# GpSimd's step in another order: finished rows, routed rows, powers of the first norm, residual plus bias, and z times u last

## The chip, the cores and the metric

The kernel runs on one core of one Trainium2 chip. The metric is the device time in microseconds, as the median of several runs. A core has five engines with a queue each, which run side by side and wait for each other by semaphores: TensorE (PE in the profile, its weight loads PEld), VectorE (DVE), ScalarE (ACT), GpSimd (POOL) and SyncE (SP), which only issues DMAs.

## The reference

The input is x with 128 x 128 tokens of 256 channels, and a context of the same shape. A layer of linear attention with a running sum is followed by a feed-forward layer in which each token goes to one of eight experts:

```python
qp = elu((layernorm(x) @ Wq + bq)) + 1          # 16 heads
kp = elu((ctx @ Wk + bk)) + 1;  v = ctx @ Wv + bv
res[t] = (sum over s <= t of kp[s] v[s]^T) @ qp[t]
Z = cumsum(qp, axis=1)                           # over the tokens
x = x + (res / Z) @ Wo + bo
h = relu(layernorm(x) @ W1 + b1);  logits = h @ W2 + b2
e = argmax(logits)
x = x + layernorm(x) @ expert_W[e] + expert_b[e]
```

The change concerns the division by Z. ScalarE makes a first estimate u of 1/Z by a logarithm and an exponential; GpSimd multiplies z (that is Z) by u; VectorE then refines u to u (2 - z u).

## The kernel before, in words

The tokens are worked in 32 groups of four tiles of 128 tokens. The program is a pipeline of six stages: in step j (0 to 36) group j is loaded, group j-1 normalised and projected to queries ("norm"), group j-2 gets its keys and values, its running sum z and the estimate u ("project"), group j-3 its attention ("attend"), group j-4 the output projection's residual sum, the second norm and the choice of expert ("merge"), and group j-5 the place of its rows in buckets by expert ("route"). From step 9 on TensorE also multiplies four blocks of 128 finished rows by their expert's weights in each step; even steps from 8 on compute a table of which rows and which expert come next. Each engine has its program written out by hand in this order, step after step (the functions called `step`), so that an instruction that waits holds all those behind it on its engine.

GpSimd's step issues, in this order: the sum of one-hot rows (L526), the scaling of x_T by the first norm's factor (L537), the second norm's powers (L500 to L505), then z times u for the group in attention (L548), the output rows of the step before, written to HBM by four indirect DMAs (L517), x_res plus the output bias (L553), four indirect DMAs that scatter the routed group's rows into the buckets (L510), and the powers of the first norm for the group loaded next (L564, L568).

Around it: ScalarE's L674 and L676 make u at the end of the step before the attention (it signals `s_zinv`). VectorE's step holds the masks of the scores (L734), the keys (L743), the values (L756), the refinement of u (L918), the running sum (L924), the statistics of the first norm (L933, L991), the queries (L767), the experts' biases (L833), the table (L797 to L824, even steps), the attention times u (L948), the choice of expert with the one-hot comparison as its last operation (L958 to L973), the experts' products plus bias (L841, from PSUM), and, at the head of the next step, the residual sum (L858) and the places of the rows (L865, L875). TensorE's step begins with the attention's scores (L1057), for which it waits until L841 of the step before has read the banks:

```python
if slots_of(j - 1):
    pe.wait_ge(s_sums, slots_of(j - 1)[-1] + 1)
```

It ends with the output projection (L1035) and the ranks within each expert (from L1139), which wait for the one-hot rows.

Of the kernel before, what the change touches and what calls it, by code (L numbers as in the profile page):

```python
# [8 lines left out]
ALU = mybir.AluOpType  # L9
# [3 lines left out]
GT = 4  # L13


def build(nc, x, xT, ctx, wq, bq, wk, bk, wv, bv, wo, bo, w1, b1, w2, b2, we, be, out):
    TILES, P, D = x.shape
# [32 lines left out]
    WEIGHTS = 16 * 6  # L50
# [8 lines left out]
    with ExitStack() as stack:  # L59
        def sb(name, shape, dt=F32):  # L60
            return stack.enter_context(nc.sbuf_tensor(name, shape, dt))
# [4 lines left out]
        def sem(name):  # L66
            return stack.enter_context(nc.semaphore(name))
# [27 lines left out]
        bias_o = sb("bias_o", [P, D])  # L95
# [12 lines left out]
        x_res = sb("x_res", [P, 2, GT, D])  # L108
# [13 lines left out]
        z = sb("z", [P, KC * N])  # L122
        u = sb("u", [P, KC * N])
# [41 lines left out]
        s_wld = sem("s_wld")  # L165
# [6 lines left out]
        s_xr = [sem("s_xr0"), sem("s_xr1")]  # L172
# [27 lines left out]
        s_zinv = sem("s_zinv")  # L200
        s_zprod = sem("s_zprod")
# [10 lines left out]
        s_xb = sem("s_xb")  # L212
# [44 lines left out]
        def n(t, per=1, k=0):  # L257

            i, d = t
            return 2 * per * i + per * d + k  # L260
# [5 lines left out]
        def half(t):  # L266
            i, d = t
            return i + d // 2

        def slot(t):  # L270
            return t[1] % 2

        def schedule(step):
            for j in range(STEPS):
                step(j, *(((j - k) // 2, (j - k) % 2) if 0 <= j - k < NG else None for k in range(STAGES)))
# [12 lines left out]
        def slots_of(j):  # L288

            return quad_of.get(j, range(0))  # L290

        def extra_slots_of(j):

            return extra_of.get(j, range(0))
# [32 lines left out]
        def group_no(t):  # L327
            return 2 * t[0] + t[1] if isinstance(t[0], int) else NG

        def measured_in(j):  # L330

            groups = {0: [0], 1: [1, 2]}.get(j, [j + 1])
            return [(g // 2, g % 2) for g in groups if g < NG]
# [130 lines left out]
        def _(pool):  # L464
# [27 lines left out]
            def column(col):  # L492
                return col[:, :].to_broadcast((P, GT))

            def scale2(merge):
                pool.wait_ge(s_mv2, n(merge, k=1))
                if group_no(merge) >= 1:
                    pool.wait_ge(s_x2n, n(merge, 4))
                    pool.wait_ge(s_rstd2, n(merge))
                pool.tensor_tensor(ve2[:, :], row[:, slot(merge), :, MEAN + 1], column(eps_col),  # L500
                                   ALU.add).then_inc(s_ve2, 1)
                pool.wait_ge(s_ve2, n(merge, k=1))
                pool.tensor_tensor(row[:, slot(merge), :, RSTD], ve2[:, :], column(neg_half),
                                   ALU.pow).then_inc(s_rstd2, 1)
                pool.tensor_copy(row[:, slot(merge), :, TOKEN].bitcast(U32),  # L505
                                 tokens[:, bass.ds(n(merge, GT), GT)]).then_inc(s_token, 1)

            def scatter_rows(route, tiles=range(GT)):
                for t in tiles:
                    pool.indirect_dma_start(  # L510
                        buckets, bass.IndirectOffsetOnAxis(place[:, slot(route), t:t + 1], 0),
                        row[:, slot(route), t, :], None).then_inc(s_bucket[slot(route)], 16)

            def scatter(slots):
                for i in slots:
                    pool.wait_ge(s_sums, i + 1)
                    pool.indirect_dma_start(out.rearrange("t p n -> (t p) n"),  # L517
                                            bass.IndirectOffsetOnAxis(rows_of(i)[:, TOKEN:TOKEN + 1].bitcast(U32), 0),
                                            rows_of(i)[:, 0:D], None,
                                            bounds_check=TOKENS - 1, oob_is_err=False).then_inc(rows_out(i), 16)  # L520

            def step(j, load, norm, project, attend, merge, route):
                if route:
                    pool.wait_ge(s_place, n(route, k=1))
                    pool.wait_ge(s_token, n(route, k=1))
                    pool.tensor_tensor(onehots[:, :, :], onehots[:, :, :], onehot[:, :, :], ALU.add).then_inc(s_hots, 1)  # L526
                    if j == STEPS - 2:
                        scatter_rows(route, range(1))
                    if j == STEPS - 1:
                        scatter_rows(route)  # L530
                if merge and j == STEPS - 2:
                    scale2(merge)
                    scatter_rows(route, range(1, GT))
                if norm:
                    pool.wait_ge(s_xT, 16 * n(norm, k=1))
                    pool.wait_ge(s_scale, 16 * n(norm, k=1))
                    pool.tensor_tensor(x_T[:, :, :], x_T[:, :, :],  # L537
                                       scale[:, :].rearrange("p (o n) -> p o n", o=1).to_broadcast((P, KC, N)),
                                       ALU.mult).then_inc(s_xs, 1)
                if merge and j < STEPS - 2:  # L540
                    scale2(merge)
                if not attend and j < STEPS - 1:
                    scatter(extra_slots_of(j))
                if not attend and j == STEPS - 1:
                    scatter(slots_of(j - 1))
                if attend:
                    pool.wait_ge(s_zinv, n(attend, k=1))
                    pool.tensor_tensor(z[:, :], z[:, :], u[:, :], ALU.mult).then_inc(s_zprod, 1)  # L548
                    scatter(slots_of(j - 1))
                    if group_no(attend) == 0:  # L550
                        pool.wait_ge(s_wld, WEIGHTS)
                    pool.wait_ge(s_xr[slot(attend)], 16 * half(attend) + 16)
                    pool.tensor_tensor(x_res[:, slot(attend), :, :], x_res[:, slot(attend), :, :],  # L553
                                       bias_o[:, :].rearrange("p (o n) -> p o n", o=1).to_broadcast((P, GT, D)),
                                       ALU.add).then_inc(s_xb, 1)
                if route and j < STEPS - 2:
                    scatter_rows(route)
                if attend:
                    scatter(extra_slots_of(j))
                for group in measured_in(j):  # L560
                    pool.wait_ge(s_mv1, n(group, k=1))
                    if group_no(group) >= 1:
                        pool.wait_ge(s_rstd1, n(group))
                    pool.tensor_tensor(ve1[:, :], mv1[:, :, 1], column(eps_col), ALU.add).then_inc(s_ve1, 1)  # L564
                    pool.wait_ge(s_ve1, n(group, k=1))
                    if group_no(group) >= 1:
                        pool.wait_ge(s_scales, 16 * n(group))
                    pool.tensor_tensor(rstd1[:, :], ve1[:, :], column(neg_half), ALU.pow).then_inc(s_rstd1, 1)  # L568
                    if group_no(group) == 0:
                        pool.memset(qsel[:, 1, :, :, :], 0.0).then_inc(s_qzero, 1)  # L570

            schedule(step)

            scatter(slots_of(STEPS - 1))
# [783 lines left out]
```

## Time and profile before

| | us |
|---|---|
| median of 3 runs | 1082.43 (1081.66 to 1083.22) |
| the profiled execution's own time | 1081.82 |
| its span, first to last instruction | 1080.1 |
| TensorE busy | 1010.5 (94%) |
| VectorE busy | 884.4 (82%) |
| GpSimd busy | 668.6 (62%) |
| ScalarE busy | 374.4 (35%) |

Times in the profile are microseconds from the start of the span. A row of a timeline gives start, duration, engine, line of the kernel, operation, the tile written and those read, and, where the engine stood idle before it, for how long and what released it. "x4" are four instructions in a row, taken together. An instruction's duration holds the time in which it is blocked after its start. The line of a helper stands for each of its calls.

### The profile page before, as it was taken

The numbers are of one execution on the slowest core, as the hardware profiler recorded it, in microseconds if no ns is written. First come the engines' busy times: TensorE is split into PE (matmuls) and PEld (weight loads), VectorE is DVE, ScalarE is ACT, GpSimd is POOL, SyncE is SP. The second block draws the span as 40 slices with busy tenths as digits, with TensorE's granted clock in tenths as the row PEclk, the third lists the DMA queues.
The fourth block names the chain that finished last, engine by engine and source line by source line (L and its number), as shares of the span: only waits on it lengthen the run. The fifth ranks groups of instructions, "written<-read, shape, count | busy, mean of one in ns | idle before, by whom it ended". The sixth has DMA issues, their size and how long they took to land.

```text
span 1080.1 us, 37750 instructions
## 1 busy us (share of the span) xinstructions
PE 1010.5 (94%) x15784; PEld 722.5 (67%) x15784; DVE 884.4 (82%) x1924; ACT 374.4 (35%) x581; POOL 668.6 (62%) x576
## 2 busy tenths in 40 slices
PE   4789999999999999999999999999999999998873
PEld 2456666676677776766777777667777676676653
DVE  5578888888998898889888888889879888998552
ACT  1333333243333343333333333433334334332210
POOL 4343555557666666676666666766666667755665
PEclk9889999999999999999999999999999999999887
DMA  5656443435455544554555444545554445441461
GB/s 180 161 162 193 128 120 102 111 127 168 127 161 163 144 117 142 158 168 127 161 163 147 119 140 156 168 134 154 165 137 124 145 154 148 114 125 41 139 215 42
DMA packets 90920, 152.52 MB, mean 141 GB/s; under 512 B 19325, under 2 KB 57856, under 8 KB 90624
## 3 DMA queue, kind: packets, MB, share of 16 engines
q1 hardware_dynamic: 67184, 107.03, 36.5%
q0 software_dynamic: 12672, 33.84, 8.6%
q10 hardware_dynamic: 10896, 9.25, 2.7%
q8 instruction: 125, 2.05, 0.8%
q14 instruction: 43, 0.35, 0.1%
HBM read 98.20 MB, written 36.13 MB: 124 GB/s over the span
## 4 chain that ended last, share of the span: by engine, by line
PE 83%; DVE 6%; DMA 4%; issue 3%; POOL 2%; ACT 1%; SPq 0%; DVEq 0%; POOLq 0%; ACTq 0%
PE b_a L1030 26%; PE b_b L1035 19%; PE b_s L1132 9%; PE b_s L1057 6%; PE b_b L1080 5%; PE b_b L1090 5%; PE b_s L1070 3%; PE b_a L1025 3%; PE b_s L1098 2%; PE b_s L1117 2%; DVE stage L734 2%; PE b_b L1132 2%; DMA scales<-rstd 1%; DMA scale<-scales 1%; ACT x2T L652 1%
## 5 line engine op out<-in xcount | busy, mean ns | idle before, releaser
L734 DVE TENSOR_TENSOR stage<-b_s,causal 128x1024 f32<-128x1024 f32 x192 | 225.7, 1216 | 11.3 <-PE b_s L1057 5.7
L517 POOL DMA_INDIRECT out<-rows x116 | 140.9, 1214 | 36.6 <-issue 30.9
L510 POOL DMA_INDIRECT buckets<-row,place x128 | 139.9, 1093 | 34.2 <-issue 33.6
L1030 PE MATMUL b_a<-x_T,wq_sb 128*128 128x512 f32 x256 | 127.4, 621 | 11.2 <-POOL x_T L537 6.4
L1030 PE MATMUL b_a<-ctxT,wk_sb 128*128 128x512 f32 x256 | 119.9, 611 | 10.5 <-DMA bias_k<-in_L_xattn_bk 9.1
L1035 PE MATMUL b_b<-wo_sb,attT 128*128 128x256 f32 x512 | 122.6, 394 | 6.7 <-DVE attT L948 6.7
L526 POOL TENSOR_TENSOR onehots<-onehots,onehot 128x32 bf16<-128x32 bf16 x32 | 7.8, 243 | 189.2 <-DVE place L875 189.2
L1035 PE MATMUL b_b<-wv_sb,ctxT 128*128 128x256 f32 x512 | 118.9, 385 | 0.0
L553 POOL TENSOR_TENSOR x_res<-x_res,bias_o 128x1024 f32<-128x1024 f32 x32 | 106.5, 3329 | 17.9 <-DMA x_res<-in_x 17.6
L1132 PE MATMUL b_s<-we_sb,x3T 128*128 x464 | 112.4, 385 | 3.0 <-DVE rows L841 2.2
L602 ACT ACTIVATE ex<-b_a,bias_k 128x512 f32<-128x512 f32 x64 | 44.0, 687 | 203.3 <-PE b_a L1030 189.0
L1035 PEld LDWEIGHTS b_b<-wo_sb,attT 128*128 128x128 f32 x512 | 97.8, 196 | 19.7 <-DVE attT L948 6.9
L1035 PEld LDWEIGHTS b_b<-wv_sb,ctxT 128*128 128x128 f32 x512 | 94.8, 190 | 15.7 <-issue 0.5
L1132 PEld LDWEIGHTS b_s<-we_sb,x3T 128*128 128x128 f32 x464 | 85.5, 190 | 26.4 <-issue 15.1
L613 ACT ACTIVATE ex<-b_a,bias_q 128x512 f32<-128x512 f32 x64 | 44.0, 687 | 146.5 <-PE b_a L1030 146.0
L743 DVE SCALAR_TENSOR_TENSOR kp<-ex,pos 128x512 f32<-128x512 f32 x64 | 81.4, 1272 | 14.5 <-ACT pos L603 14.4
L1030 PEld LDWEIGHTS b_a<-ctxT,wk_sb 128*128 128x128 f32 x256 | 46.6, 192 | 61.7 <-issue 46.8
L537 POOL TENSOR_TENSOR x_T<-x_T,scale 128x1024 f32<-128x1024 f32 x32 | 76.6, 2394 | 17.6 <-DMA scale<-scales 17.6
L948 DVE TENSOR_TENSOR attT<-b_b,u 128x512 f32<-128x512 f32 x64 | 41.2, 685 | 53.6 <-PE b_b L1090 53.3
L1057 PEld LDWEIGHTS b_s<-qsel,kp 32*128 32x128 f32 x2048 | 63.7, 188 | 29.7 <-issue 21.6
L1080 PEld LDWEIGHTS b_b<-stage,vsel 128*32 128x32 f32 x4096 | 61.4, 110 | 32.6 <-issue 26.9
L1057 PE MATMUL b_s<-qsel,kp 32*128 32x128 f32 x2048 | 76.0, 285 | 4.8 <-DVE stage L734 4.8
(134 smaller groups left out, 1781.9 us busy)
## 6 DMA issues: line engine op xcount, KB each, us to landing
x_in<-in_x SPq DMA_DIRECT2D x32, 512.0 KB, 4.1
ctxT<-in_ctx SPq DMA_DIRECT2D x32, 512.0 KB
x_T<-in_xT SPq DMA_DIRECT2D x32, 512.0 KB, 4.7
qsel<-qp SPq DMA_DIRECT2D x256, 64.0 KB, 2.4
x_res<-in_x SPq DMA_DIRECT2D x32, 512.0 KB
rows<-buckets SPq DMA_DIRECT2D x116, 130.0 KB
scale<-scales ACTq DMA_DIRECT2D x32, 256.0 KB, 4.8
stage<-buckets SPq DMA_DIRECT2D x20, 130.0 KB, 3.7
```

What stands on the lines that cost most here:

```text
L510: pool.indirect_dma_start(buckets, bass.IndirectOffsetOnAxis(place[:, slot(route), t:t + 1], 0), row[:, slot(route), t, :], None).then_inc ...
L517: pool.indirect_dma_start(out.rearrange("t p n -> (t p) n"), bass.IndirectOffsetOnAxis(rows_of(i)[:, TOKEN:TOKEN + 1].bitcast(U32), 0), ro ...
L537: pool.tensor_tensor(x_T[:, :, :], x_T[:, :, :], scale[:, :].rearrange("p (o n) -> p o n", o=1).to_broadcast((P, KC, N)), ALU.mult).then_i ...
L553: pool.tensor_tensor(x_res[:, slot(attend), :, :], x_res[:, slot(attend), :, :], bias_o[:, :].rearrange("p (o n) -> p o n", o=1).to_broadc ...
L734: dve.tensor_tensor(dst.rearrange("p g h s q -> p g (h s) q"), b_s[:, :, 256 * t:256 * t + 256].rearrange("p g (a q) -> p g a q", q=C), ca ...
L743: dve.scalar_tensor_tensor(kp[:, slot(group), h, :], ex[:, h, :], 1.0, pos[:, h, :], ALU.min, ALU.add).then_inc(s_kp, 1)
L1030: last = pe.matmul(dst, w[:, k, P * h:P * h + P], rows[:, k, :], start=(k == 0), stop=(k == KC - 1))
L1035: last = pe.matmul(dst, lhsT[:, k, P * t:P * t + P], w[:, k, :], start=(k == 0), stop=(k == KC - 1))
L1057: last = pe.matmul(b_s[:, g, 256 * t + 128 * h:256 * t + 128 * h + 128], kp[strip(g), a, h, at:at + P], qsel[strip(g), a, h, :, at + C:at ...
L1080: pe.matmul(b_b[strip(g), t % 2, 256 * h + P * (t // 2) + C:256 * h + P * (t // 2) + P], vsel[:, d, t, RG * h + g, s, :], sc1[:, t, g, h, ...
L1090: last = pe.matmul(b_b[strip(g), odd, 256 * h + P * pair:256 * h + P * pair + C], vsel[C * odd:C * odd + C, d, 2 * pair + odd, RG * h + g, ...
L1132: last = pe.matmul(product_at(i), x3T[:, i // QUAD % 2, i % QUAD, P * k:P * k + P], we_sb[:, k, bass.ds(e, 1), :], start=(k == 0), stop=(k ...
```

## The change

GpSimd's step gets another order. z times u is taken out of the step in which its group is in attention and put at the end of the step before, where the group is in "project"; there it waits for u, which ScalarE makes in that same step. The residual plus bias goes behind the routed rows and the powers of the first norm. No instruction is added or removed, and no other engine's program changes (line numbers behind the edit are two higher in the changed kernel).

```diff
--- before.py
+++ after.py
@@ -544,15 +544,7 @@
                 if not attend and j == STEPS - 1:
                     scatter(slots_of(j - 1))
                 if attend:
-                    pool.wait_ge(s_zinv, n(attend, k=1))
-                    pool.tensor_tensor(z[:, :], z[:, :], u[:, :], ALU.mult).then_inc(s_zprod, 1)
                     scatter(slots_of(j - 1))
-                    if group_no(attend) == 0:
-                        pool.wait_ge(s_wld, WEIGHTS)
-                    pool.wait_ge(s_xr[slot(attend)], 16 * half(attend) + 16)
-                    pool.tensor_tensor(x_res[:, slot(attend), :, :], x_res[:, slot(attend), :, :],
-                                       bias_o[:, :].rearrange("p (o n) -> p o n", o=1).to_broadcast((P, GT, D)),
-                                       ALU.add).then_inc(s_xb, 1)
                 if route and j < STEPS - 2:
                     scatter_rows(route)
                 if attend:
@@ -568,6 +560,16 @@
                     pool.tensor_tensor(rstd1[:, :], ve1[:, :], column(neg_half), ALU.pow).then_inc(s_rstd1, 1)
                     if group_no(group) == 0:
                         pool.memset(qsel[:, 1, :, :, :], 0.0).then_inc(s_qzero, 1)
+                if attend:
+                    if group_no(attend) == 0:
+                        pool.wait_ge(s_wld, WEIGHTS)
+                    pool.wait_ge(s_xr[slot(attend)], 16 * half(attend) + 16)
+                    pool.tensor_tensor(x_res[:, slot(attend), :, :], x_res[:, slot(attend), :, :],
+                                       bias_o[:, :].rearrange("p (o n) -> p o n", o=1).to_broadcast((P, GT, D)),
+                                       ALU.add).then_inc(s_xb, 1)
+                if project:
+                    pool.wait_ge(s_zinv, n(project, k=1))
+                    pool.tensor_tensor(z[:, :], z[:, :], u[:, :], ALU.mult).then_inc(s_zprod, 1)
 
             schedule(step)
```

GpSimd in two steady steps (x_T, z, u, x_res and the buckets as above; ve and rstd are the powers), before:

```order
L548 TENSOR_TENSOR z<-z,u 128x1024
L517 DMA out<-rows 16384x256 x4
L553 TENSOR_TENSOR x_res<-x_res,bias_o 128x1024
L510 DMA buckets<-row,place 132224x260 x4
L564 TENSOR_TENSOR ve<-mv,eps_col 128x4
L568 TENSOR_TENSOR rstd<-ve,neg_half 128x4
L526 TENSOR_TENSOR onehots<-onehots,onehot 128x32
L537 TENSOR_TENSOR x_T<-x_T,scale 128x1024
L500 TENSOR_TENSOR ve<-row,eps_col 128x4
L503 TENSOR_TENSOR row<-ve,neg_half 128x4
L505 COPY row<-tokens 128x4
L548 TENSOR_TENSOR z<-z,u 128x1024
```

and in the changed kernel:

```order
L517 DMA out<-rows 16384x256 x4
L510 DMA buckets<-row,place 132224x260 x4
L556 TENSOR_TENSOR ve<-mv,eps_col 128x4
L560 TENSOR_TENSOR rstd<-ve,neg_half 128x4
L567 TENSOR_TENSOR x_res<-x_res,bias_o 128x1024
L572 TENSOR_TENSOR z<-z,u 128x1024
L526 TENSOR_TENSOR onehots<-onehots,onehot 128x32
L537 TENSOR_TENSOR x_T<-x_T,scale 128x1024
L500 TENSOR_TENSOR ve<-row,eps_col 128x4
L503 TENSOR_TENSOR row<-ve,neg_half 128x4
L505 COPY row<-tokens 128x4
L517 DMA out<-rows 16384x256 x4
```

The product of z and u has moved behind x_res, ahead of the next step's L526, and x_res behind the powers (L556, L560).

GpSimd at the start, steps 2 to 4, before:

```order
L564 TENSOR_TENSOR ve<-mv,eps_col 128x4
L568 TENSOR_TENSOR rstd<-ve,neg_half 128x4
L537 TENSOR_TENSOR x_T<-x_T,scale 128x1024
L548 TENSOR_TENSOR z<-z,u 128x1024
L553 TENSOR_TENSOR x_res<-x_res,bias_o 128x1024
L564 TENSOR_TENSOR ve<-mv,eps_col 128x4
L568 TENSOR_TENSOR rstd<-ve,neg_half 128x4
L537 TENSOR_TENSOR x_T<-x_T,scale 128x1024
```

and in the changed kernel:

```order
L556 TENSOR_TENSOR ve<-mv,eps_col 128x4
L560 TENSOR_TENSOR rstd<-ve,neg_half 128x4
L572 TENSOR_TENSOR z<-z,u 128x1024
L537 TENSOR_TENSOR x_T<-x_T,scale 128x1024
L556 TENSOR_TENSOR ve<-mv,eps_col 128x4
L560 TENSOR_TENSOR rstd<-ve,neg_half 128x4
L567 TENSOR_TENSOR x_res<-x_res,bias_o 128x1024
L572 TENSOR_TENSOR z<-z,u 128x1024
L537 TENSOR_TENSOR x_T<-x_T,scale 128x1024
```

The first product now stands ahead of the second x_T shown there, and the first x_res behind the powers of step 3.

GpSimd in step 34 and the head of step 35, before:

```order
L500 TENSOR_TENSOR ve<-row,eps_col 128x4
L503 TENSOR_TENSOR row<-ve,neg_half 128x4
L505 COPY row<-tokens 128x4
L548 TENSOR_TENSOR z<-z,u 128x1024
L517 DMA out<-rows 16384x256 x4
L553 TENSOR_TENSOR x_res<-x_res,bias_o 128x1024
L510 DMA buckets<-row,place 132224x260 x4
L517 DMA out<-rows 16384x256 x4
```

and in the changed kernel:

```order
L500 TENSOR_TENSOR ve<-row,eps_col 128x4
L503 TENSOR_TENSOR row<-ve,neg_half 128x4
L505 COPY row<-tokens 128x4
L517 DMA out<-rows 16384x256 x4
L510 DMA buckets<-row,place 132224x260 x4
L517 DMA out<-rows 16384x256 x4
L567 TENSOR_TENSOR x_res<-x_res,bias_o 128x1024
```

Here x_res has moved behind eight DMAs, and the product has left the step.

## Rows read from the trace of the kernel before

**Rows 1.** The page: shares of the chain; a costly group (count | busy, mean ns).

```profile
PE 83%; DVE 6%; DMA 4%; issue 3%; POOL 2%; ACT 1%; SPq 0%; DVEq 0%; POOLq 0%; ACTq 0%
...
L734 DVE TENSOR_TENSOR stage<-b_s,causal 128x1024 f32<-128x1024 f32 x192 | 225.7, 1216 | 11.3 <-PE b_s L1057 5.7
```

**Rows 2.** Timeline, step 19 into 20: start us, duration us, engine, line, tiles.

```profile
547.66 1.06 ACT L676 ACTIVATE u<-u 128x1024 f32<-128x1024 f32 x1
...
548.84 0.19 DVE L973 TENSOR_TENSOR onehot<-iota_m,first 128x32 bf16<-128x32 f32 x1
548.95 1.65 DVE L841 SCALAR_TENSOR_TENSOR rows<-b_s,rows 128x256 f32<-128x256 f32 x4
...
551.51 1.17 PE L1057 MATMUL b_s<-qsel,kp 32*128 32x128 f32 x32
...
552.60 0.19 DVE L875 TENSOR_REDUCE place<-ranked 128x4 uint32<-128x32 f32 x1
...
552.82 2.36 DVE L734 TENSOR_TENSOR stage<-b_s,causal 128x1024 f32<-128x1024 f32 x2
552.87 0.24 POOL L526 TENSOR_TENSOR onehots<-onehots,onehot 128x32 bf16<-128x32 bf16 x1 [6.11 <-DVE place L875]
...
556.24 0.95 PE L1057 MATMUL b_s<-qsel,kp 32*128 32x128 f32 x24
```

**Rows 3.** Timeline, step 19: the product beside VectorE's two L743.

```profile
526.11 0.66 DVE L743 SCALAR_TENSOR_TENSOR kp<-ex,pos 128x512 f32<-128x512 f32 x1
...
528.04 2.36 POOL L548 TENSOR_TENSOR z<-z,u 128x1024 f32<-128x1024 f32 x1
528.98 1.97 DVE L743 SCALAR_TENSOR_TENSOR kp<-ex,pos 128x512 f32<-128x512 f32 x1
```

**Rows 4.** Timeline, end of step 9.

```profile
238.81 1.06 ACT L676 ACTIVATE u<-u 128x1024 f32<-128x1024 f32 x1
...
242.91 1.17 PE L1057 MATMUL b_s<-qsel,kp 32*128 32x128 f32 x32
```

**Rows 5.** Timeline, end of step 31.

```profile
916.71 1.06 ACT L676 ACTIVATE u<-u 128x1024 f32<-128x1024 f32 x1
...
920.54 1.17 PE L1057 MATMUL b_s<-qsel,kp 32*128 32x128 f32 x32
```

**Rows 6.** Timeline, last step: GpSimd and VectorE starting almost together.

```profile
1025.83 0.24 POOL L526 TENSOR_TENSOR onehots<-onehots,onehot 128x32 bf16<-128x32 bf16 x1 [1.02 <-DVE place L875]
1025.85 0.24 DVE L799 TENSOR_TENSOR free<-whole,taken 1x8 f32<-1x8 f32 x1
```

**Rows 7.** Timeline, step 18: the table's operations and the idle time behind them.

```profile
511.46 0.15 DVE L799 TENSOR_TENSOR free<-whole,taken 1x8 f32<-1x8 f32 x1
...
514.53 0.69 DVE L948 TENSOR_TENSOR attT<-b_b,u 128x512 f32<-128x512 f32 x1 [1.11 <-PE b_b L1090]
```

**Rows 8.** Timeline, the start: steps 2 and 3.

```profile
44.35 1.06 ACT L676 ACTIVATE u<-u 128x1024 f32<-128x1024 f32 x1
...
47.16 2.34 POOL L537 TENSOR_TENSOR x_T<-x_T,scale 128x1024 f32<-128x1024 f32 x1 [3.27 <-DMA scale<-scales]
...
55.94 2.39 POOL L553 TENSOR_TENSOR x_res<-x_res,bias_o 128x1024 f32<-128x1024 f32 x1 [4.12 <-DMA x_res<-in_x]
...
56.67 2.74 DVE L918 SCALAR_TENSOR_TENSOR u<-z,u 128x1024 f32<-128x1024 f32 x1
...
64.68 0.80 PE L1035 MATMUL b_b<-wo_sb,attT 128*128 128x256 f32 x1 [5.07 <-DVE attT L948]
```

**Rows 9.** Timeline, the end: steps 34 and 35.

```profile
994.48 3.74 DVE L918 SCALAR_TENSOR_TENSOR u<-z,u 128x1024 f32<-128x1024 f32 x1
...
994.72 2.41 POOL L553 TENSOR_TENSOR x_res<-x_res,bias_o 128x1024 f32<-128x1024 f32 x1
...
1004.47 1.30 DVE L858 TENSOR_TENSOR row<-b_b,x_res 128x512 f32<-128x512 f32 x2 [1.42 <-DMA buckets<-row,place]
...
1010.20 0.69 PE L1117 MATMUL b_a<-ident,rows 128*128 128x128 f32 x2 [0.25 <-DMA rows<-buckets]
```

## The prediction

> **What bounds the kernel now.** I read the page's chain of work first: TensorE carries 83% of it, VectorE 6% [rows 1]. Then I read the timelines of one step of the loop, of the start and of the end. In the steady steps TensorE goes from instruction to instruction without a gap, and GpSimd waits 6.11 us at the head of a step for VectorE's L875 [rows 2]. So a shorter or longer GpSimd step costs nothing by itself there. What counts is (a) whom a moved GpSimd instruction blocks, since it lands beside other work of VectorE, and (b) the start and the end, where TensorE does wait.
>
> How the two engines disturb each other is in the trace. The product of z and u (L548, 2.36 us) began at 528.04; VectorE's L743, which reads two tensors in SBUF and takes 0.66 us alone, was marked as started at 528.98 and ended at 530.95, 0.55 after the product's end at 530.40 [rows 3]. L734, which reads PSUM and one tensor in SBUF, stands beside a product in every step and is not held: its 192 instructions average 1216 ns [rows 1], and two without any product beside them take 2.36 [rows 2]. So a large GpSimd operation holds off VectorE's operations with two SBUF inputs until it ends, and lets those with a PSUM input pass.
>
> **The change part by part.** Nothing is added or removed: the same 32 products, 32 residual sums, DMAs and powers are issued. z times u leaves the middle of step j+1 and goes to the end of step j.
>
> *Where it lands.* It now waits for ScalarE's second activation (L676), which in step 19 ends at 547.66 + 1.06 = 548.72. GpSimd is free then (it idles up to 552.87), and wakes about 0.08 after a release: L875 ends at 552.60 + 0.19 = 552.79, L526 starts at 552.87 [rows 2]. So the product stands at 548.80 to 551.15. Behind it in the queue wait only L526 and L537 of the next step, from 552.87 on: nothing lost on GpSimd.
>
> *Whom it meets.* At 548.84 VectorE starts L973, the one-hot comparison; both its inputs are in SBUF. If the product is first by those 0.04 us, L973 ends at about 551.22 (0.07 after the product; L743's end lay its own duration less 0.12 after, so I take 0.19 less 0.12) instead of 549.03. The four L841 behind it end 1.57 later (548.95 + 1.65 - 549.03), at 552.79. TensorE's L1057 of the next step must not overwrite the banks that L841 reads; it started at 551.51, 0.91 after the last L841 [rows 2]. With 0.05 for the signal it starts at L676's end + 0.08 + 2.35 + 0.07 + 1.57 + 0.05 = + 4.12, that is 552.84: **1.33 us late in that step**. In step 9, L676 ends at 239.87 and L1057 stood at 242.91: 1.08 late [rows 4]. In step 31: 917.77 + 4.12 - 920.54 = 1.35 [rows 5]. VectorE then has no second debt: L734 moves from 552.82 to about 555.0 and ends at 557.4, while TensorE asks for it 4.73 behind its own late L1057 (556.24 - 551.51 [rows 2]), at 557.6.
>
> *In which steps.* Rows of experts are multiplied in steps 9 to 33, 25 of them (the first is step 9 [rows 4], one of the last step 31 [rows 5]); before step 9 TensorE reaches the logits sooner and L973 comes well ahead of L676's end. Of the 25, the start of L973 lies 0.11 to 0.12 behind L676's end in 16, 0.18 to 0.44 in 8, and ahead of it in one (step 29). In the 16 the two are within 0.04 us of each other, and in the 8 the product is clearly first. Rows near to such a tie: L526 on GpSimd at 1025.83 and L799 on VectorE at 1025.85; L799 took 0.24 [rows 6] against 0.15 elsewhere [rows 7], so GpSimd won. At the end, L918 on VectorE is marked at 994.48, and x_res on GpSimd at 994.72 still went through undisturbed in 2.41 while L918 took 3.74 [rows 9]. I take it that GpSimd wins in the odd steps. The even steps also fill a table (small operations from L797 on, most with two SBUF inputs), and x_res now comes behind the powers, right into them: by my count of GpSimd's queue it starts about 21.7 us into the step and holds the table's last operations for up to 2.3 us. VectorE had 1.11 us to spare there before L948 [rows 7] and gains about 1 more because L743 is no longer held; so L948, and with it L676, comes 0 to 0.25 later and L973 slips ahead. When L973 is first, the product waits 0.2, L767 is held until the product ends, so that it ends some 0.7 later than at present, and L734's margin of 1.1 covers it: no cost. So I count eleven odd steps from 9 to 31 without 29, at 1.02 to 1.35 each: **+13.6 us**. Bounds of this term: 0 if VectorE wins every race, and 13.6 + 12 x 1.4 = 30.4 if GpSimd wins in the even steps too.
>
> Whether L841 itself (one input in PSUM, one in SBUF) would be held beside a product, no row of before shows directly; the nearest row is L734's, which is not. The Trainium skill, page "SBUF — State Buffer", section "Who interferes with whom", states that a VectorE instruction with at most one SBUF input does not contend with GpSimd, and that with two SBUF inputs it contends with a GpSimd instruction that reads SBUF. By that rule L841 runs free and only L973 and L767 can be held, which leaves the sum as it is; without it the whole block would be held whoever wins the race, and the sum would be that of the second rival below. The trace agrees with it in L743 (held, 1.97 us) and L734 (not held, 1216 ns).
>
> *The rest of the move in steady steps.* The output and bucket DMAs start 2.35 and about 6 us earlier; their readers have slack. x_res comes about 4 us later and is needed only in the next step's L858. The powers of the first norm are ready earlier, but their transfer is issued behind L676 on ScalarE's queue as before. Cost 0 each; the cover is TensorE's gapless row.
>
> *Start.* The product of group 0 ends at 44.35 + 1.06 + 0.08 + 2.35 = 47.84, so the scaling L537 starts there and not at 47.16: +0.68. x_res, which held L918 until 58.33 (L918 took 2.74, and needed 1.08 once free), now waits for the powers and comes after it: -1.53. Both stand ahead of L948, for which TensorE's L1035 waited 5.07 us [rows 8]. Sum **-0.85**; bounds -1.5 and +0.7.
>
> *End.* In step 34 the product (2.35) and x_res (2.41) no longer stand ahead of the last-but-two bucket DMAs, whose landing VectorE's L858 waited for (1.42 us) and whose rows TensorE turned until 1010.89 [rows 9]. But x_res now stands behind eight DMAs of about 1.28 each, and L858 needs it: 1007.1 instead of 1004.47, if step 33 pays its stall too. The transposes, no longer waiting for rows, then end at about 1010.4. I take **-0.5**; bounds -2.4 (no stall in step 33) and +1.
>
> Sum: -0.85 + 13.6 - 0.5 = +12.25 on the profiled execution's 1081.82 (0.61 below the median of the runs, 1082.43). On the median: **1094.7 us**, 1.1% slower.
>
> **The rivals.**
> 1. *Only the late ones lose.* In the 16 ties VectorE is first. For it speaks that a release of GpSimd by ScalarE is not in the trace and may take more than 0.08. Then five odd steps before 33 pay, at 1.1 each as in step 9, 5.5 together: with -0.85 and -0.5, +4.2: 1086.6.
> 2. *Every step pays.* The even steps are not late enough, or L841 is held as well. For it speaks the row of L918, held although marked first. +30.4 - 0.85 - 0.5 = +29: 1111.5.
> 3. *Faster.* L973 is too short to be held by more than the product's first reads (a held L799 lost only 0.09, though to a short operation). Then the start gives 0.85 and the end 2.4, because x_res and the product are gone from ahead of the bucket DMAs: 1079.2. It decides from the point where L973 stays under about 1 us in all 25 steps, since TensorE's margin before L1057 is 0.9. Against it stands L743, held to the product's very end [rows 3].
>
> **How the numbers follow.** Forecast 45%, rival 1 12%, rival 2 28%, rival 3 15%. The range leaves out rival 3 and the little above rival 2: 1085 to 1113. About 0.2% (2.2 us) is what a measurement of this kernel can tell from no change. Rival 3 gives 12% faster and 3% within; rival 1 3% within; the rest, 82%, is slower.
>
> **What would show it.** In the changed profile: GpSimd's L572 starting within 0.1 us of the end of ScalarE's second activation in the steady steps; VectorE's one-hot comparison taking 2.3 to 2.5 us instead of 0.19 in the odd steps and 0.19 in the even ones; TensorE idle 1.0 to 1.4 us before the first scores of the following step, released by L841's successor; L743 at 0.7 instead of 1.97 behind the powers of the second norm; L918 at the start 1.2 instead of 2.74. It is wrong if the comparison stays at 0.19 in all steps, if L841's line lasts over 0.5 beside the product, or if TensorE's idle time grows elsewhere.

## The result and the profile after

The changed kernel takes **1127.25 us** (median of 8 runs, 1122.91 to 1131.42) against 1083.29 (1081.65 to 1086.13) for the kernel before: a ratio of **1.0406 [1.0385, 1.0428]**, or 44 us slower. The profiled executions are 1131.03 (span 1129.31) and 1081.82 (span 1080.10). The direction was forecast; the time lies above the range.

The page of the changed kernel first (shares of the chain; costly groups with count | busy, mean ns | idle before). Lines behind the edit moved by 2: L973 is now L975, L841 L843, L1057 L1059.

```profile
PE 76%; DVE 9%; issue 7%; ACT 3%; DMA 3%; POOL 1%; DVEq 0%; POOLq 0%; ACTq 0%; SPq 0%
...
L572 POOL TENSOR_TENSOR z<-z,u 128x1024 f32<-128x1024 f32 x32 | 75.1, 2346 | 123.1 <-ACT u L678 123.0
```

Against [rows 1], TensorE's share of the chain falls from 83% to 76%, VectorE's rises from 6% to 9%, and "issue" stands at 7%. The product waits for ScalarE (123 us in all), as meant. What TensorE waits for (engine, line, what; us in all, times, longest):

```profile
PE b_s L1059 <- DVE rows L843: 24.7, 24, 1.1
PE b_b L1082 <- issue: 11.0, 12, 2.2
...
PE b_b L1037 <- DVE attT L950: 7.3, 2, 3.7
PE b_a L1141 <- DVE onehot L975: 6.8, 4, 2.0
```

The pitch of a step is the time from its first scores (L1059) to those of the next step. The spans of the two profiled executions differ by 49.2 us (the medians by 44), and by the pitches this splits as follows. Of steps 9 to 33, 24.7 us are the first line above; the other 15.1 lie almost wholly (14.4) in steps 12 to 17, 23 to 28 and 33.

| Place | Forecast | Measured |
|---|---|---|
| up to step 5 | -0.85 | +0.3 |
| steps 5 to 8 | 0 | **+11.1** (pitches 27.9, 28.0, 27.9, 31.2 to 30.1, 30.0, 31.7, 34.3) |
| steps 9 to 33, one-hot held | +13.6 (11 steps) | **+24.7** (24 steps; where nothing else is lost, a pitch of 30.7 becomes 31.7) |
| steps 9 to 33, the rest | 0 | **+15.1** (pitches up to 34.5) |
| step 34 on | -0.5 | -1.9 |

*The forecast wait.* The end of step 19 (timeline: start, us, engine, line; answers to [rows 2]):

```profile
575.55 1.06 ACT L678 ACTIVATE u<-u 128x1024 f32<-128x1024 f32 x1
...
576.68 2.35 POOL L572 TENSOR_TENSOR z<-z,u 128x1024 f32<-128x1024 f32 x1 [3.95 <-ACT u L678]
...
576.98 2.09 DVE L975 TENSOR_TENSOR onehot<-iota_m,first 128x32 bf16<-128x32 f32 x1
579.00 1.65 DVE L843 SCALAR_TENSOR_TENSOR rows<-b_s,rows 128x256 f32<-128x256 f32 x4
...
580.57 0.67 DVE L769 SCALAR_TENSOR_TENSOR qp<-ex,pos 128x512 f32<-128x512 f32 x1
...
580.70 1.17 PE L1059 MATMUL b_s<-qsel,kp 32*128 32x128 f32 x32 [0.98 <-DVE rows L843]
```

The product starts 0.07 behind the activation's end (576.61) and is 0.30 ahead of the comparison, which now ends at 579.07, 0.04 behind the product. The four L843 take 1.65 us as before, but here they come behind the product; whether they can run beside one, the experiments show. L1059 starts 4.09 behind the activation, where 4.12 was forecast.

*Steps 5 to 8.* The end of step 5:

```profile
119.92 0.38 DVE L993 BATCH_NORM_AGGREGATE mv<-st 128x2 f32<-128x6 f32 x4
...
120.39 0.55 POOL L556 TENSOR_TENSOR ve<-mv,eps_col 128x4 f32<-128x4 f32 x1 [10.19 <-DVE mv L993]
...
122.05 2.34 POOL L567 TENSOR_TENSOR x_res<-x_res,bias_o 128x1024 f32<-128x1024 f32 x1
...
122.48 1.96 DVE L965 TENSOR_TENSOR tied<-logits,top 128x32 f32<-128x32 f32 x1
...
124.45 2.34 POOL L572 TENSOR_TENSOR z<-z,u 128x1024 f32<-128x1024 f32 x1
124.48 2.36 DVE L968 TENSOR_TENSOR logits<-tied,iota_m 128x32 f32<-128x32 f32 x1
...
127.09 0.19 DVE L975 TENSOR_TENSOR onehot<-iota_m,first 128x32 bf16<-128x32 f32 x1
...
127.34 0.19 PE L1141 MATMUL b_a<-onehot,before 128*128 128x32 bf16 x1 [1.99 <-DVE onehot L975]
```

GpSimd waits for VectorE's variances (L993) with its powers (L556), so x_res and the product stand back to back on VectorE's choice of the expert: L965 and L968 take 1.96 and 2.36 instead of 0.19 each, and TensorE's L1141 waits 2.0 us for the one-hots. In step 8, the first with a table, x_res also holds the table's L819 (2.29), and TensorE's L1037 waits 3.72 for attT instead of 1.61.

*The rest of steps 9 to 33.* TensorE in step 13, then the DMA view of 367.4 to 368.5 (the engines' load in tenths over 40 slices; then the queue's packets, MB and share of the 16 engines' time):

```profile
368.65 0.42 PE L1082 MATMUL b_b<-stage,vsel 128*32 128x64 f32 x14
369.78 0.54 PE L1082 MATMUL b_b<-stage,vsel 128*32 128x64 f32 x23 [0.71 <-issue]
```

```profile
DMA  9498998994985989595919499019199409399337
...
q8 instruction: 1, 0.02, 5.4%
```

TensorE stops at 369.07 in the middle of a row of small matmuls and waits for nothing that the profile names ("issue"). From 360.0 to 367.4 the queue of SyncE's loads alone had taken 89.1% of the DMA engines' time for 2.09 MB, and no packet of the queue "instruction" had passed. The packet of that queue ran from 367.45 to 368.41; TensorE goes on 1.37 after its end. Twelve such gaps inside one line in these steps (0.5 to 2.6 us, 13.1 in all) end 1.22 to 1.45 behind the end of such a packet; the kernel before has two there, of 0.6 each, 1.36 and 1.46 behind one. The page counts 125 packets of 16 KB, for 31,568 matmuls and weight loads: one for every 253. So it looks as if TensorE had run out of instructions; an experiment below tests it. The gaps are 11.9 us more than before; the other 3 of the 15.1 are spread over many steps, and where they come from isn't shown.

### The profile page after: what moved, and what is told of

Read it like the earlier page. It is cut to its first block, busy times and chain, and to the rows that moved or that the text cites. A ratio compares the mean times of both kernels' runs of the same rounds, so it can differ in the third digit from the quotient of the medians.

```text
span 1129.3 us, 37750 instructions
## 1 busy us (share of the span) xinstructions
PE 1017.8 (90%) x15784; PEld 723.1 (64%) x15784; DVE 915.3 (81%) x1924; ACT 374.5 (33%) x581; POOL 646.8 (57%) x576
## 4 chain that ended last, share of the span: by engine, by line
PE 76%; DVE 9%; issue 7%; ACT 3%; DMA 3%; POOL 1%; DVEq 0%; POOLq 0%; ACTq 0%; SPq 0%
PE b_a L1032 26%; PE b_b L1037 15%; PE b_s L1134 9%; PE b_s L1059 6%; PE b_b L1092 4%; DVE rows L843 4%; PE b_s L1072 3%; PE b_b L1082 3%; PE b_a L1027 3%; ACT x2T L654 3%; PE b_s L1119 2%; PE b_s L1100 2%; PE b_b L1134 1%; DMA scales<-rstd 1%; DVE logits L968 1%
## 5 line engine op out<-in xcount | busy, mean ns | idle before, releaser
L510 POOL DMA_INDIRECT buckets<-row,place x128 | 171.5, 1340 | 38.0 <-issue 36.7
L572 POOL TENSOR_TENSOR z<-z,u 128x1024 f32<-128x1024 f32 x32 | 75.1, 2346 | 123.1 <-ACT u L678 123.0
L517 POOL DMA_INDIRECT out<-rows x116 | 116.5, 1004 | 34.3 <-issue 31.6
L1037 PE MATMUL b_b<-wo_sb,attT 128*128 128x256 f32 x512 | 122.7, 394 | 7.3 <-DVE attT L950 7.3
L1037 PE MATMUL b_b<-wv_sb,ctxT 128*128 128x256 f32 x512 | 118.9, 385 | 0.0
L1037 PEld LDWEIGHTS b_b<-wo_sb,attT 128*128 128x128 f32 x512 | 97.7, 196 | 20.4 <-DVE attT L950 7.5
L1037 PEld LDWEIGHTS b_b<-wv_sb,ctxT 128*128 128x128 f32 x512 | 94.8, 190 | 15.7 <-issue 0.5
L1059 PE MATMUL b_s<-qsel,kp 32*128 32x128 f32 x2048 | 76.5, 287 | 29.2 <-DVE rows L843 24.7
L1059 PEld LDWEIGHTS b_s<-qsel,kp 32*128 32x128 f32 x2048 | 64.1, 189 | 55.9 <-DVE rows L843 26.9
L950 DVE TENSOR_TENSOR attT<-b_b,u 128x512 f32<-128x512 f32 x64 | 41.2, 684 | 54.8 <-PE b_b L1092 54.6
L1082 PE MATMUL b_b<-stage,vsel 128*32 128x64 f32 x4096 | 74.3, 221 | 11.3 <-issue 11.0
L537 POOL TENSOR_TENSOR x_T<-x_T,scale 128x1024 f32<-128x1024 f32 x32 | 75.9, 2372 | 14.4 <-DMA scale<-scales 14.3
L1032 PEld LDWEIGHTS b_a<-x_T,wq_sb 128*128 128x128 f32 x256 | 44.6, 193 | 53.7 <-issue 42.3
```

The costliest lines, as they stand in the source:

```text
L510: pool.indirect_dma_start(buckets, bass.IndirectOffsetOnAxis(place[:, slot(route), t:t + 1], 0), row[:, slot(route), t, :], None).then_inc ...
L517: pool.indirect_dma_start(out.rearrange("t p n -> (t p) n"), bass.IndirectOffsetOnAxis(rows_of(i)[:, TOKEN:TOKEN + 1].bitcast(U32), 0), ro ...
L537: pool.tensor_tensor(x_T[:, :, :], x_T[:, :, :], scale[:, :].rearrange("p (o n) -> p o n", o=1).to_broadcast((P, KC, N)), ALU.mult).then_i ...
L1032: last = pe.matmul(dst, w[:, k, P * h:P * h + P], rows[:, k, :], start=(k == 0), stop=(k == KC - 1))
L1037: last = pe.matmul(dst, lhsT[:, k, P * t:P * t + P], w[:, k, :], start=(k == 0), stop=(k == KC - 1))
L1059: last = pe.matmul(b_s[:, g, 256 * t + 128 * h:256 * t + 128 * h + 128], kp[strip(g), a, h, at:at + P], qsel[strip(g), a, h, :, at + C:at ...
```

## The experiments

Three losses were to be told apart: H (the held one-hot comparison), C (the choice and the table in steps 5 to 8) and F (late instructions). Each run's ratio is to the kernel before on the same chip.

### The product alone

```diff
-   if attend: wait s_zinv(attend); z = z * u        (ahead of the output DMAs)
+   if project: wait s_zinv(project); z = z * u      (end of the step)
```

> Before, with z times u alone moved to the end of the step; x_res stays between the output and the bucket DMAs. My theory by now has three losses in the changed kernel: H, the product holds the one-hot comparison in steps 9 to 33 (24 x 1.05 = +25 us); C, in steps 5 to 8 the residual sum and the product, both behind the powers, hold the choice of the expert and the last table (+11); F, TensorE runs out of instructions because their 16 KB transfers come late (+12). Here H stays and C goes (x_res is done long before the choice). F hangs on whether VectorE's delay of some 0.9 us or the crowding of output and bucket DMAs makes the transfers late: with the first F stays. So 1083 + 25 + (0 to 12) - 1 = 1107 to 1119; the comparison takes about 2.1 us in steps 9 to 33, and TensorE waits 2.0 us for ranks in no step from 5 to 8. Rival (the loss belongs to the other moved steps): 1083 to 1090.

Measured 1118.93 (1112.72 to 1122.83), ratio 1.0317 [1.0268, 1.0366].

```profile
PE b_s L1058 <- DVE rows L842: 25.6, 25, 1.1
PE b_b L1081 <- issue: 11.2, 12, 2.0
```

Steps 5 to 8 are back at 28.0, 28.0, 27.9 and 31.1 us. The product alone makes H and F; for F it doesn't matter whether x_res stands between the output and the bucket DMAs or behind both.

### The residual sum alone

```diff
-   x_res = x_res + bias     (between the output and the bucket DMAs)
+   x_res = x_res + bias     (behind the powers)
```

> Before, with the residual sum alone moved behind the routed rows and the powers; z times u stays in the next step. My theory: H 0, F 0; of C only one held operation of the choice per step 5 to 8 (up to 2.0 us, which TensorE's late arrival at the ranks nearly covers) and the last table's held operation in step 8 (+2.1). In even steps x_res holds an operation of the table, which has about 1 to 2 us of room. So 1083 + 2 to 5 = 1085 to 1088. Rival (x_res behind the powers carries the loss by itself): 1100 or more, with the attention's transposed result late in every even step.

Measured 1078.57 (1075.83 to 1083.96), ratio **0.9967 [0.9946, 0.9989]**: 0.3% faster, with an interval that just leaves out no change, where a small loss was expected. The loss in step 8 is there (pitch 33.4 against 31.2), but two gains were left out. At the start VectorE's L919 isn't held: it takes 1.22 against 2.74 in [rows 8], and step 3 shrinks from 28.96 to 26.48 us. And VectorE's second query product (L767 before) is free of x_res, at a mean of 669 ns instead of 876. So this half of the change costs nothing on the whole. The loss of steps 5 to 7 needs both moves: their pitches are those of before here (27.8, 27.9 and 28.1) as with the product alone.

### The residual sum ahead of the powers

```diff
+   x_res = x_res + bias     (behind the routed rows, ahead of the powers)
    powers of the first norm
-   x_res = x_res + bias
    z = z * u
```

> The changed kernel, but the residual sum ahead of the powers (behind the routed rows). My theory: C goes, since GpSimd adds the residual while VectorE has not yet the variances; H and F stay: 1127 - 11 = 1116 (1113 to 1119), with the pitch of steps 5 to 8 back at 27.9 to 28.1 us and 31.2 and that of steps 18 to 22 unchanged at 31.7. Rival (the product alone makes the loss of steps 5 to 8): 1124 to 1128.

Measured 1110.63 (1100.98 to 1112.07), ratio 1.023 [1.017, 1.0289]. Steps 5 to 8 are at 27.8, 28.0, 28.1 and 31.2: C is gone, 11.0 us of pitch. The time fell by more than expected, since H fell too:

```profile
PE b_s L1058 <- DVE rows L842: 15.9, 16, 1.1
PE b_b L1081 <- issue: 12.1, 12, 1.8
```

16 waits instead of 24. Where one is missing (step 18):

```profile
521.70 4.26 DVE L834 TENSOR_TENSOR rows<-rows,bias_e 128x256 f32<-128x256 f32 x4
...
522.98 2.36 POOL L554 TENSOR_TENSOR x_res<-x_res,bias_o 128x1024 f32<-128x1024 f32 x1
...
530.81 0.19 DVE L974 TENSOR_TENSOR onehot<-iota_m,first 128x32 bf16<-128x32 f32 x1
...
531.38 2.35 POOL L571 TENSOR_TENSOR z<-z,u 128x1024 f32<-128x1024 f32 x1 [4.51 <-ACT u L677]
```

x_res holds the four L834 (4.26 us instead of 1.42 in the kernel before), the table and the attention's output come late, and with them the exponential: the comparison is done before the product starts. That is the escape which the prediction gave the even steps. With x_res here nine of the 25 steps escape, all even; in the changed kernel only step 32 does.

### The product behind the one-hot comparison

```diff
    if project:
+       if merge: wait s_hot(merge)
        wait s_zinv(project); z = z * u
```

> The changed kernel, but the product also waits for VectorE's one-hot comparison, so that it starts some 0.3 us later and never stands beside it. My theory: H goes whole (-25), since the sums of the expert rows read PSUM and one SBUF tensor and aren't held; F goes wholly or for the larger part if it came from VectorE's delay (-6 to -12); of C the held first operation stays (-8 of 11). So 1081 to 1090. Rival (the sums, too, are held beside a GpSimd product): they would end about 1.2 us later than now, 1127 to 1150. Rival on F (the crowding of DMAs makes the instructions late): 1092 to 1096, with TensorE gaps of 0.5 to 2.6 us in its L1082 as now.

Measured 1090.97 (1088.94 to 1092.57), ratio 1.0078 [1.0048, 1.0108], just above the expected range. No wait for L845 is left at the first scores, and the sums run beside the product without loss:

```profile
557.89 0.19 DVE L977 TENSOR_TENSOR onehot<-iota_m,first 128x32 bf16<-128x32 f32 x1
558.00 1.65 DVE L845 SCALAR_TENSOR_TENSOR rows<-b_s,rows 128x256 f32<-128x256 f32 x4
558.16 2.35 POOL L574 TENSOR_TENSOR z<-z,u 128x1024 f32<-128x1024 f32 x1 [4.54 <-DVE onehot L977]
559.57 1.49 DVE L771 SCALAR_TENSOR_TENSOR qp<-ex,pos 128x512 f32<-128x512 f32 x1
```

So H comes from the product's start ahead of the comparison. Of C only step 8 is left, at 35.3 us against 31.2; steps 5 to 7 are at 27.8, 27.8 and 27.9. F stays in large part, as its rival said:

```profile
PE b_b L1084 <- issue: 9.4, 13, 1.1
```

The last timeline row above may be a part of why: the product now holds L771 (1.49 instead of 0.67 us), the second factor of the queries, for whose result SyncE's next copies and loads wait.

### The comparison with one input in PSUM

```diff
-   tensor_reduce(first, logits, min);  onehot = (iota_m8 == first)
+   tensor_reduce(b_s[:, 0, 64:68], logits, min);  onehot = (iota_m8 == b_s[:, 0, 64:68])
```

> The changed kernel, but the least expert number is reduced into PSUM, so that the one-hot comparison has one SBUF input instead of two; GpSimd's order and starts stay. If the hold comes from two SBUF inputs, the comparison takes about 0.2 us beside the product, the sums of the rows run free, and the 24 waits of about 1.05 us go: 1127 - 25 = 1102 (1098 to 1106), with the waits for ranks in steps 5 to 8 (their held operations keep two SBUF inputs) and TensorE's gaps for instructions left. Rival (any small VectorE operation beside a large GpSimd one is held, or the comparison waits for something else): 1125 to 1129 and 2.1 us for the comparison as now.

Measured 1094.99 (1093.05 to 1099.81), ratio 1.0126 [1.0082, 1.0169].

```profile
560.09 2.36 POOL L572 TENSOR_TENSOR z<-z,u 128x1024 f32<-128x1024 f32 x1 [3.95 <-ACT u L678]
...
560.40 0.19 DVE L975 TENSOR_TENSOR onehot<-iota_m,b_s 128x32 bf16<-128x32 f32 x1
560.50 1.65 DVE L843 SCALAR_TENSOR_TENSOR rows<-b_s,rows 128x256 f32<-128x256 f32 x4
```

GpSimd's order is that of the changed kernel and the product still starts 0.3 ahead, yet the comparison takes 0.19. So the cause of H is the two inputs in SBUF. The Trainium skill, page "SBUF — State Buffer", section "Who interferes with whom", states that a VectorE instruction with at most one SBUF input, outside the 2-port modes, does not contend with GpSimd; this run agrees, 0.19 against 2.09. The sums (L843), with one input in PSUM, run beside the product at 1.65 here as they do in the fourth experiment. The time is 3 us below the expected range; F shrank as well, while C stayed:

```profile
PE b_b L1082 <- issue: 7.1, 13, 1.0
...
PE b_a L1141 <- DVE onehot L975: 6.8, 4, 2.0
```

### The residual input loaded a step earlier

```diff
    SyncE, step j:  x_in, ctxT
-   load x_res of attend
    rows of experts, x_T
+   load x_res of project (the next step's attend)
    copies into qsel
```

> The changed kernel, but SyncE issues each load of x_res (512 KB) behind the load of x_T of the step before, out of the burst of four loads (about 2 MB in 8 us) behind which TensorE's 16 KB instruction transfers land late. If the burst delays them, TensorE's gaps of 0.5 to 2.6 us in L1082 go, and nothing else: 1127 - 12 = 1115 (1112 to 1118). Rival (the gaps come from the GpSimd DMAs alone or from something other than the transfers): gaps as now, 1124 to 1129.

Measured 1116.82 (1112.43 to 1118.55), ratio 1.0329 [1.0296, 1.0362]: F goes, H and C stay.

```profile
PE b_s L1059 <- DVE rows L843: 23.6, 23, 1.1
...
PE b_a L1141 <- DVE onehot L975: 6.0, 3, 2.0
...
PE b_b L1082 <- issue: 1.9, 3, 1.4
```

So TensorE's gaps do come from late instruction packets behind SyncE's burst of loads: with 512 KB less in it the packets pass earlier (last table row below) and the gaps are gone.

### A filler in the product's old place

```diff
    if attend:
+       six fills of a [128, 256] scratch tensor, one after the other
        output DMAs
```

> The kernel with the product behind the one-hot comparison, with six small fills of a scratch tensor (some 2.4 us of GpSimd, 1 KB a partition) where the product used to stand, ahead of the output DMAs. If the output DMAs' earlier start in the burst of loads makes TensorE's instructions late, TensorE's gaps in L1082 (9.5 us over eleven steps) go: 1091 - 9 = 1082 (1079 to 1086). Rival (the instructions are late for another reason, such as the place of the bucket DMAs): 1089 to 1093, with gaps as before.

Measured 1089.10 (1086.87 to 1091.03), ratio 1.0065 [1.0039, 1.0092]; its base is the fourth experiment (1090.97).

```profile
PE b_b L1090 <- issue: 5.9, 10, 1.1
```

The time lies in the rival's range and only 1.9 us below the base, but the gaps shrank, to 5.9 us from 9.4: the truth is between the two expectations. The table puts the runs together, worked out from the traces. Its times are medians over steps 9 to 30, in us behind the step's first scores: SyncE's first load, GpSimd's first output DMA, and the start of the first instruction packet later than 10 us. The last column is the sum of TensorE's "issue" gaps over 0.25 us in these steps.

| Kernel | loads issued | first output DMA | instruction packet | gaps |
|---|---|---|---|---|
| before | 4.98 | 9.84 | 13.17 | 0.6 |
| residual alone | 4.97 | 9.84 | 13.28 | 1.2 |
| filler | 5.80 | 10.70 | 13.96 | 6.2 |
| one input in PSUM | 5.51 | 7.74 | 14.07 | 6.1 |
| product behind the one-hot | 5.80 | 8.32 | 14.34 | 8.5 |
| changed | 5.74 | 8.25 | 14.58 | 10.9 |
| changed, x_res loaded earlier | 5.73 | 8.25 | 12.92 | 0.4 |

The later the packet, the more gaps, nearly without exception. Two things can make it late: the loads start 0.8 later against TensorE, behind VectorE's late query product, and the output DMAs start 1.6 earlier, inside the burst. The filler takes back only the second, and the gaps fall from 8.5 to 6.2 us. That the first does the rest is argued and not shown: no run has early outputs with early loads.

### A mixed order

The residual sum behind the powers, but ahead of them in step 8. The last product was also meant to go to the end of the step before, behind the one-hot comparison. The edit doesn't do that: its condition names step 34, and the last group is in "project" in step 33. So all 32 products stand at their old place (L549 in this kernel; the last at 983.50 us, in step 34).

> Before, with the residual sum behind the powers in every step but step 8 (there ahead of them), and the product at its old place but in the last step that has one, where it stands at the end of the step before, behind the one-hot comparison. My theory: the gain of the residual sum alone (1078.6), less the held table operation of step 8 (2.2), less about 3 at the end, where the bucket DMAs no longer stand behind the product: 1073 to 1076. Rival (the end's gain needs the product late in all steps, or step 8's loss comes back later): 1077 to 1080.

Measured **1075.49** (1073.97 to 1078.28), ratio **0.9939 [0.9911, 0.9966]**: 0.6% faster than the kernel before. The pitch of step 8 is 31.4 us, against 33.4 with the residual alone, as expected. That the time lies in the expected range is partly luck, as the 3 us foreseen for the end belonged to the product that didn't move: 1078.6 less the 2.0 of step 8 is 1076.6, and the median lies 1.1 below it, within the spread of the runs. Step 34 on, where this program is that of the residual alone, takes 98.0 us in one profiled execution and 99.5 in the other; so a difference of 1.5 us at the end tells nothing.

### The mixed order with the earlier load

> The mixed order (residual sum behind the powers but in step 8, product at its old place but the last one) with x_res loaded one step earlier, behind the load of x_T. My theory: the two gaps for instructions left there go (1.2 us), and the first groups no longer share their loads with x_res (1 to 2 us at the start): 1075.5 - 3 = 1071 to 1074. Rival (the load at the end of a step now collides with another transfer that is waited for, such as x_T or the scales): 1075 to 1080.

Here too every product stands at its old place.

Measured 1075.04 (1072.57 to 1076.90), ratio 0.9927 [0.9908, 0.9945]: not told apart from the last, and above the 1071 to 1074 that was expected. The gaps inside steps 9 to 30 are gone (0.0), but the first scores of step 4 stand at 72.0 us instead of 69.3, and step 34 on takes 99.9 us instead of 98.0.

### All three losses mended

The changed kernel with the product behind the one-hot comparison, x_res ahead of the powers in step 8, and the earlier load of x_res.

> The changed order with all three losses mended and the product still last: it waits for the one-hot comparison (H), the residual sum stands ahead of the powers in step 8 (C), and x_res is loaded one step earlier, out of the burst (F). If the three terms add up to the loss, it is 1091 - 3.9 (step 8) - 9 (gaps) - 1 (start) = 1077 (1074 to 1080), at or below the kernel before. Rival (the terms overlap, or the late product has another cost): 1083 to 1090.

Measured 1077.42 (1074.50 to 1079.18), ratio 0.9948 [0.993, 0.9967], as expected. The chain:

```profile
PE 85%; DVE 3%; ACT 3%; DMA 3%; issue 3%; POOL 1%; POOLq 0%; ACTq 0%; DVEq 0%; SPq 0%
```

The three mends take back 49.8 us of the changed kernel's 1127.25: the whole loss of 44, and 6 more.

## Why the prediction was right and wrong

**Right.** The held comparison and its price: the product 0.07 behind the activation, the comparison held to its end, TensorE late by 0.97 to 1.09 (1.02 to 1.35 forecast), L745 at a mean of 0.67 instead of 1.32, L920 at 1.22. That the sums (L843) aren't held beside a product, the fourth and fifth experiments show. The rival "faster" fell: the comparison is held to the product's end. At the start TensorE's wait for attT in step 3 fell from 5.07 to 3.54, the 1.53 that was forecast, and its wait for L537 rose by 1.0 instead of 0.68; but the kernels' first scores of step 3 lie anywhere between 41.2 and 45.0 us, so the sum of -0.85 can't be judged. At the end the -1.9 lies within its bounds (-2.4, +1), but with differences of 1.5 between equal programs there it proves little.

**Wrong: "so L948, and with it L676, comes 0 to 0.25 later and L973 slips ahead".** This was to free the even steps. GpSimd wins in all 13 odd steps from 9 to 33 (12.8 us) and in 11 of the 12 even ones as well (11.9 us, forecast at 0), so that the term is 24.7 instead of 13.6. The near ties, 0.11 to 0.12 in the kernel before, weren't ties after: the comparison starts 0.37 to 0.38 behind the activation in most steps. In the kernel before, the last early sums (L1090) took about 1.08 us where they take 0.86 in the changed one, and attT followed 0.30 behind them instead of 0.04; so the activation is now earlier against the logits. The same 0.37 to 0.38 stands with the residual alone and with the product alone, where GpSimd's work beside the early sums has moved too; what of it lengthened them was not separated. The prediction took the distances of before as those of after. A delay that would have beaten 0.11 doesn't beat 0.37, as step 18 shows:

```profile
538.62 2.34 POOL L567 TENSOR_TENSOR x_res<-x_res,bias_o 128x1024 f32<-128x1024 f32 x1
538.69 2.30 DVE L819 SCALAR_TENSOR_TENSOR jumped<-slot_no,taken,jumped 1x8 f32<-1x8 f32 x1
...
541.37 1.27 DVE L950 TENSOR_TENSOR attT<-b_b,u 128x512 f32<-128x512 f32 x2
...
544.95 2.35 POOL L572 TENSOR_TENSOR z<-z,u 128x1024 f32<-128x1024 f32 x1 [3.99 <-ACT u L678]
545.16 2.18 DVE L975 TENSOR_TENSOR onehot<-iota_m,first 128x32 bf16<-128x32 f32 x1
```

x_res holds the table as foretold (L819, 2.30 us), attT starts right behind the table, about 0.15 us late, and yet the comparison comes 0.21 behind the product. The second rival, every step pays, was nearer in this part (30.4 for the held steps).

**Wrong: the steps before 9 at nothing.** The prediction asked only whether the comparison meets the product there. It didn't follow the powers, which now stand ahead of x_res and the product and wait for L993, until 120.39 in step 5. That costs 11.1 us; the third experiment takes them away.

**Wrong: "The output and bucket DMAs start 2.35 and about 6 us earlier; their readers have slack … Cost 0 each".** The readers had slack. A third party hadn't: TensorE's own instructions, whose packets pass through the same DMA engines. The gaps are 13.1 us, 11.9 more than before, and with the sixth experiment's earlier load the time falls by 10.4. Likewise "L734's margin of 1.1 covers it: no cost" for a late query product: L734 was covered, and SyncE's copies and loads behind that product start 0.8 later; what this adds isn't settled. "TensorE's gapless row" was named as cover, but a row without gaps isn't a margin. The last of the prediction's own signs of being wrong, idle time of TensorE growing elsewhere, is what these two parts show.

## What to carry to other kernels

A race that stands within 0.1 us in the trace of before says nothing of after when the change also moves work ahead of either runner: price both outcomes in every step, and work out how each runner's own start shifts. For a moved instruction, list whom it holds, who waits behind it in its queue, and which transfers start at another time; a long unrolled program has one more user of the DMA engines, its instruction stream. Where GpSimd held a small VectorE operation with two SBUF inputs, putting one small operand into PSUM ended the hold here. And before an edit's time is read, its trace should show the instruction at the place that was meant.

## What the runs showed of the hardware

*Late instructions.* In steps 9 to 33 TensorE stood still twelve times for 0.5 to 2.6 us until 1.22 to 1.45 us after a 16 KB packet of the queue "instruction", behind some 2 MB of loads. The Trainium skill, page "Runtime: NRT & Kernel Launch", section "Instruction fetch mechanics", says that the engine fetches blocks of 16 KiB ahead through a DMA queue of its own and that the cost is mostly hidden. In the kernel before that holds but for two gaps of 0.6; in the changed kernel it doesn't, at 13.1 us.

*Between the product and the comparison, who starts first wins, down to 0.02 us.* With the product alone, step 18:

```profile
534.30 2.35 POOL L571 TENSOR_TENSOR z<-z,u 128x1024 f32<-128x1024 f32 x1 [3.13 <-ACT u L677]
534.32 2.38 DVE L974 TENSOR_TENSOR onehot<-iota_m,first 128x32 bf16<-128x32 f32 x1
```

With the residual sum ahead of the powers, step 24:

```profile
720.66 0.19 DVE L974 TENSOR_TENSOR onehot<-iota_m,first 128x32 bf16<-128x32 f32 x1
720.69 2.38 POOL L571 TENSOR_TENSOR z<-z,u 128x1024 f32<-128x1024 f32 x1 [4.84 <-ACT u L677]
```

0.02 us ahead, GpSimd holds the comparison for 2.38; 0.03 behind, it doesn't. It isn't so for every pair: in [rows 9] L918 is marked 0.24 us ahead of x_res and is held all the same (3.74 us), while x_res takes its usual 2.41. Why isn't shown.
